# Slice stage: the first tap and the normalised rows move to ScalarE, the B and C convolution moves ahead of the exponential's result, and the first turned weights are copied ahead of the root

## Chip, core and metric

The kernel runs on one core of one Trainium2 chip. The metric is the device time of one execution in microseconds (us). Executions of the same kernel lie within about 0.3% of each other; the runs before the change took 4814.7 to 4831.2 us.

## What is computed

Four blocks are applied one after the other to `x` (128 graphs x 128 nodes x 128 features), each as `x = x + f(layernorm(x))`: a graph convolution with `adj`, a mixture of experts with graph attention as its gate, a second graph convolution (with a leaky slope), and the block that matters here, slices of tokens mixed by a bidirectional state-space model:

```python
def _hydra(u, in_w, conv_w, conv_b, dt_bias, A_log, Dp, fcD_w, norm_w, out_w):
    zxbcdt = u @ in_w.T                       # z, xBC and dt
    ...
    dt = jax.nn.softplus(dt + dt_bias)
    xp = jnp.pad(xBC, ((0, 0), (K - 1, 0), (0, 0)))
    xBC = sum((xp[:, k:k + L, :] * conv_w[:, k] for k in range(K))) + conv_b   # K = 3 taps
    xBC = jax.nn.silu(xBC)
    ...                                       # scan forward and backward over G = 64 slices
    yg = y * jax.nn.silu(z)
    yg = yg * jax.lax.rsqrt(jnp.mean(jnp.square(yg), -1, keepdims=True) + 1e-05) * norm_w
    return yg @ out_w.T
...
sw = jax.nn.softmax((xm @ W_slice.T + b_slice) / temp, axis=-1)
snorm = sw.sum(2)
st = jnp.einsum('bhnc,bhng->bhgc', fx, sw) / (snorm + 1e-05)[..., None]
...
ot = _hydra(st, ...)
out = jnp.einsum('bhgc,bhng->bhnc', ot, sw).transpose(0, 2, 1, 3).reshape(B, N, D_INNER)
return out @ out_w.T + out_b
```

All of it is float32 with 8 heads of width 64.

## The kernel before

The program runs in stages on one core: a first stage (first convolution and the experts' shares), the attention stage (gathers by edge), a short lead stage, and the slice stage, which begins about 2890 us into the span and lasts to its end. Only the slice stage is touched.

The slice stage works in 32 units of four graphs (`QUAD` = 4, so 512 tokens a unit). Each engine has its own program, `unit(q, u, following, convolved, gated)`, written out by hand; `over_units` calls it in a loop of 8 units a turn and writes the last turn out. Engines meet at semaphores only: `done(engine, name, ...)` waits until the named step of this unit (or of its k-th part) has been counted. Within an engine the order in the code is the order of execution, so a wait holds up everything behind it on that engine.

Three pieces of work are interleaved in one unit. The unit's own: TensorE multiplies the slices `uT` by the input weights (`dt`, then B and C into bank 3, then the four blocks of x into banks 1 and 2, then z), VectorE turns `dt` into decays by a series, GpSimd spreads them (`steps_of`), VectorE convolves B and C and x over the slices with three taps (`conv`), ScalarE applies Silu (`bcT`, `xT`), then the scan (`gram`, `scan_f`, `scanT`), `y`, `yg`, the mean square `ms` with its root, the mixing product into `oT`, `z_out` and the sum `out`. Second, the following unit's tokens (`following`): `measure` (mean and variance of the rows of `x_sb`), the root on ScalarE, `normalize` (the rows `xn`), TensorE's turn of them, `logits`, `lower` (minus the maximum), `raise_` (Exp), `softmax` (`sw`), the turned weights `swT` (copied from bank 0 by ScalarE's `keep_swT`), the slices (`slices` on TensorE, `slice_tokens` on VectorE, giving `st`), their turn (`turn_slices`, `keep_stT`), and `widen`, which gives the next `uT`. Third, the second graph convolution of a unit four further on (`convolved`, and `gated` for its expert mixing): `gate`, `measure_mixed`, `g_xs`, `g_sum`, `g_act`, `g_xo`; units 0 to 27 have it.

On TensorE the second half of a unit is: `mix_half(1)`, `turn_weights` 0, `slices` 0, `z_out_of` 0, `turn_weights` 1, `turn_slices` 0, `slices` 1, `z_out_of` 1, `turn_weights` 2, `turn_slices` 1, and so on. `turn_weights` j waits for `swT_ready` of j - 1, since all four use bank 0; `turn_slices` j waits for `st_ready` of j. ScalarE's `weigh` waits for `rms_ready`, VectorE's reciprocal of `ms_root`.

A function of ScalarE is found in a table; where the next function isn't in the one that is loaded, the compiler puts a table load ahead of it. A steady unit has six: for `dt_exp` (Exp), `bcT` (Silu), `kept_part` (Exp), the last part of `zT` (Silu), the first `expo` (Exp) and `ms_root` (Sqrt).

`norm_steps`, `soft_steps` and the like are chains: VectorE increments a semaphore at each link and waits for it before it reads what it just wrote.

Of the kernel before, what the change touches and what calls it, by code (L numbers as in the profile page):

```python
# [1539 lines left out]
def slice_stage(nc, ident, x_in, x_out, t, x1, shares, gates, adj_turned):  # L1540
# [20 lines left out]
    with ExitStack() as ctx:  # L1561
# [193 lines left out]
        inv = sb("inv", [P, QUAD])  # L1755
        xn = sb("xn", [P, QUAD, P])
# [70 lines left out]
        names = ("x_free x_kept_free xo_free root_asked root_ready xn_ready xnT_in_psum xnT_ready logits_in_psum "  # L1827
# [41 lines left out]
        block_of = lambda k, c: bank[k + c // 2][:, (c % 2) * T:(c % 2 + 1) * T]  # L1869

        with nc.Block() as block:
# [288 lines left out]
            def _(act):  # L2160
# [22 lines left out]

                def keep_xnT(q, u):
                    done(act, "xnT_in_psum", q, u)
                    nc.scalar.copy(xnT[:, :, :], bank[1][:, :]).then_inc(s["xnT_ready"], 1)
# [7 lines left out]
                def start(q, u):  # L2194
                    nc.scalar.copy(g_gate[:, :, :], gates[:, LEAD * QUAD:(LEAD + 1) * QUAD, :]).then_inc(s["g_gate_kept"], 1)
                    take_root(q, u)
                    keep_xnT(q, u)
# [7 lines left out]
                def unit(q, u, following, convolved, gated):  # L2205
# [8 lines left out]
                    if convolved:  # L2214
# [4 lines left out]
                        last.then_inc(s["g_xs_ready"], 1)  # L2219
                    done(act, "bc_conv_ready", q, u)  # L2220
                    for c in range(2):
                        last = nc.scalar.activation(bcT[:, c], conv[c * HALF:(c + 1) * HALF, C], ACT.Silu)
                    last.then_inc(s["bcT_ready"], 1)
                    for k in range(2):
# [34 lines left out]
                    if following:  # L2259
                        raise_(*following, 3)  # L2260
                    done(act, "ms_asked", q, u)
                    nc.scalar.activation(ms_root[:, :], ms[:, :], ACT.Sqrt).then_inc(s["ms_root_ready"], 1)
                    if following:
                        keep_swT(*following, 0)
# [20 lines left out]
            def _(dve):  # L2285
# [49 lines left out]
                def normalize(q, u):  # L2335
                    done(dve, "root_ready", q, u)
                    norm_steps.link(nc.vector.reciprocal(inv[:, :], root[:, :]))
                    for j in range(QUAD):
                        last = ts(xn[:, j, 0:P - 1], x_sb[:, u % 2, j, 0:P - 1], mean[:, j:j + 1], inv[:, j:j + 1],
                                  ALU.subtract, ALU.mult)  # L2340
                    last.then_inc(s["xn_ready"], 1)
                    done(dve, "xn_ready", q, u)
                    dve.sem_inc(s["x_free"], 1)
                    norm_steps.end()
# [23 lines left out]
                def start(q, u):  # L2368
# [4 lines left out]
                    normalize(q, u)  # L2373
# [8 lines left out]
                    soft_steps.end()  # L2382

                def unit(q, u, following, convolved, gated):
# [4 lines left out]
                    if convolved:  # L2389
# [11 lines left out]
                        op1=ALU.max).then_inc(s["dt_asked"], 1)  # L2401
                    done(dve, "dt_exp_ready", q, u)
# [22 lines left out]
                    def taps(c):  # L2425
                        if c < C:
                            return (conv[:, c], block_of(1, c).rearrange("p (j g) -> p j g", j=QUAD),
                                    conv_x[:, c], convb_x[:, c:c + 1])
                        return (conv[:, C], bank[3][:, 0:T].rearrange("p (j g) -> p j g", j=QUAD), conv_bc[:, :],
                                convb_bc[:, :])  # L2430

                    def convolve(blocks):
                        for k in range(K):
                            for c in blocks:
                                to, x, tap, b = taps(c)
                                tap_k = tap[:, K - 1 - k:K - k]
                                if k == 0:
                                    last = ts(to, x, tap_k, b, ALU.mult, ALU.add)  # L2438
                                else:
                                    last = stt(out=to[:, :, k:G], in0=x[:, :, 0:G - k], scalar=tap_k,  # L2440
                                               in1=to[:, :, k:G], op0=ALU.mult, op1=ALU.add)
                            if k < K - 1:
                                link(last)
                        return last

                    done(dve, "bc_in_psum", q, u)
                    convolve((C,)).then_inc(s["bc_conv_ready"], 1)
# [22 lines left out]
                    if following:  # L2470
                        normalize(*following)
# [151 lines left out]
```

## Time and profile before

| | |
|---|---|
| median of 3 runs | 4820.93 us (4814.71 to 4831.23) |
| profiled execution | 4848.33 us |
| its span | 4846.6 us |
| slice stage in the span | about 2890 to 4846 us, 32 units |
| busy over the whole span | PE 67%, weight loads 52%, DVE 81%, ACT 36%, POOL 31% |

PE is TensorE's products, DVE VectorE, ACT ScalarE, POOL GpSimd. A row of an engine's order of time has the start in us from the beginning of the span, the length, the engine, the line of the kernel, the operation, what it writes and reads, the shapes, how many instructions are merged in it, and in brackets the idle time before it with what ended it. Instructions of one engine overlap a little, so the step from start to start is somewhat shorter than the length. A row of busy times has the stretch, its length, the busy us (and instructions) of PE, the weight loads, DVE, ACT and POOL, the granted clock of TensorE as a share of full speed, and the share and rate of the DMA.

### The profile page before, as it was taken

How to read it: one execution, taken by the hardware profiler on the slowest of the kernel's cores; microseconds unless marked ns; L12 is line 12 of the kernel's file. 1: busy time of each engine (PE TensorE's matmuls, PEld its weight loads, DVE VectorE, ACT ScalarE, POOL GpSimd, SP SyncE). 2: the span in 40 equal slices, each digit the busy share in tenths (PEclk: the TensorE clock that was granted, in tenths of full speed). 3: DMA queues.
4: the chain of work that ended last, by engine and by line, in shares of the span. 5: the costliest groups of instructions: out<-in, count | busy, mean ns of one | idle time of the engine just before them, and what ended most of it. 6: DMA issues, size and time to landing. Idle time of an engine off the chain costs nothing. (4 is left out here: it accounts for less than half of the span.)

```text
span 4846.6 us, 75959 instructions
## 1 busy us (share of the span) xinstructions
PE 3235.3 (67%) x24126; PEld 2501.2 (52%) x24126; DVE 3946.7 (81%) x10001; ACT 1742.1 (36%) x3288; POOL 1512.1 (31%) x1494
## 2 busy tenths in 40 slices
PE   4898999982222222222222128999999999999999
PEld 3555655551222222222222126777787777777777
DVE  8999999996677777777777746888888888888875
ACT  3555555550111111111111113444454444444543
POOL 1321111100777777777777000111111111111111
PEclk8888888885555555555555557899999999999999
DMA  2221121211111111111111030111111111111100
GB/s 89 70 73 65 61 65 61 72 54 49 12 11 12 11 12 11 11 11 11 11 11 11 21 106 27 44 45 45 45 45 51 45 45 45 44 45 44 34 14 10
DMA packets 279301, 187.55 MB, mean 39 GB/s; under 512 B 85957, under 2 KB 238945, under 8 KB 278778
## 3 DMA queue, kind: packets, MB, share of 16 engines
q1 hardware_dynamic: 235770, 148.38, 10.4%
q0 software_dynamic: 43264, 35.74, 4.4%
q8 instruction: 152, 2.49, 0.2%
q14 instruction: 115, 0.94, 0.1%
HBM read 111.11 MB, written 72.89 MB: 38 GB/s over the span
## 5 line engine op out<-in xcount | busy, mean ns | idle before, releaser
L1050 POOL DMA_INDIRECT att_rows<-table,att_edges x1152 | 1090.0, 946 | 389.2 <-issue 353.8
L1086 PE MATMUL att_sums_ps<-att_msg_parts,att_hot 128*128 128x60 bf16 x1152 | 80.9, 234 | 859.7 <-DVE att_msg_parts L1236 859.7
L1086 PEld LDWEIGHTS att_sums_ps<-att_msg_parts,att_hot 128*128 128x128 bf16 x1152 | 61.6, 125 | 871.4 <-DVE att_msg_parts L1236 871.4
L379 POOL TENSOR_TENSOR one_xo<-one_act_out,one_xo 128x512 f32<-128x512 f32 x32 | 107.0, 3345 | 872.2 <-ACT one_act_out L530 872.2
L408 PEld LDWEIGHTS one_share_ps<-one_w,one_hid 128*128 128x128 f32 x2048 | 295.3, 229 | 115.6 <-issue 115.6
L1175 DVE TENSOR_TENSOR att_hot<-att_const_ps,att_near_f 128x2304 bf16<-128x2304 f32 x129 | 329.9, 2557 | 4.4
L1098 ACT COPY att_hotT<-att_hotT_ps 128x640 bf16<-128x640 bf16 (+1 forms) x258 | 152.3, 642 | 490.2 <-PE att_hotT_ps L1060 490.2
L408 PE MATMUL one_share_ps<-one_w,one_hid 128*128 128x128 f32 x2048 | 323.1, 321 | 0.0
L455 PE MATMUL one_hid_ps<-one_xnT,one_w 128*128 128x512 f32 x512 | 281.5, 688 | 18.3 <-ACT one_hid L547 18.3
L2041 PE MATMUL hy_bank<-hy_uT,hy_in_wT 128*128 128x256 f32 x1024 | 252.3, 404 | 0.0
L2113 PE MATMUL hy_bank<-hy_yg,hy_mix_w 128*128 128x256 f32 x1024 | 247.4, 398 | 1.1 <-DVE hy_yg L2488 1.1
L1928 POOL DMA_DIRECT2D x<-hy_g_xo x28 | 22.3, 797 | 697.9 <-DVE hy_g_xo L2523 697.9
L2033 PE MATMUL hy_bank<-hy_uT,hy_in_wT 128*128 128x256 f32 x1024 | 239.9, 396 | 0.0
L1915 POOL TENSOR_TENSOR hy_steps_of<-hy_either,hy_decay_of 128x512 f32<-128x512 f32 x128 | 129.3, 1037 | 317.7 <-DVE hy_decay_of L2420 317.7
L2113 PEld LDWEIGHTS hy_bank<-hy_yg,hy_mix_w 128*128 128x128 f32 x1024 | 196.6, 195 | 47.8 <-issue 16.1
L2041 PEld LDWEIGHTS hy_bank<-hy_uT,hy_in_wT 128*128 128x128 f32 x1024 | 202.6, 201 | 34.6
L2033 PEld LDWEIGHTS hy_bank<-hy_uT,hy_in_wT 128*128 128x128 f32 x1024 | 199.7, 195 | 35.6
L405 PE MATMUL one_share_ps<-one_b_row,one_ones_row 1*128 1x512 f32 x256 | 163.6, 723 | 57.8 <-ACT one_share L516 30.1
L1108 ACT ACTIVATE att_weight<-att_w_arg 128x36 f32<-128x36 f32 x128 | 29.8, 233 | 467.6 <-DVE att_w_arg L1215 467.6
L547 ACT ACTIVATE one_hid<-one_hid_ps,one_b 128x512 f32<-128x512 f32 x256 | 173.8, 695 | 66.7 <-PE one_hid_ps L455 66.3
L1080 PE MATMUL att_near_ps<-att_near_parts,att_hotT 128*128 128x16 bf16 x1152 | 52.1, 176 | 209.2 <-DVEq L1200 209.2
L1183 DVE TENSOR_TENSOR att_above<-att_rows,att_const_ps 128x576 bf16<-128x576 f32 x128 | 96.5, 754 | 99.8 <-issue 86.8
(475 smaller groups left out, 8883.6 us busy)
## 6 DMA issues: line engine op xcount, KB each, us to landing
shares<-one_share SPq DMA_DIRECT2D x32, 1024.0 KB, 4.2
hy_share<-shares SPq DMA_DIRECT2D x112, 256.0 KB, 2.7
att_rows<-table,att_edges POOLq DMA_INDIRECT x1152, 2.4
one_x<-in_x SPq DMA_DIRECT2D x32, 256.0 KB, 3.3
one_adj<-in_adj SPq DMA_DIRECT2D x32, 256.0 KB, 3.5
adj_turned<-one_adjT SPq DMA_DIRECT2D x32, 256.0 KB, 4.5
x<-one_xo SPq DMA_DIRECT2D x32, 256.0 KB, 2.4
hy_x<-x SPq DMA_DIRECT2D x32, 256.0 KB, 3.2
```

Of the source, the lines that this page charges most:

```text
L405: nc.tensor.matmul(share_ps[:, j % 2].rearrange("p e f -> p (e f)"), ones_row[:, :], b2_row[:, :], start=True, stop=False, skip_group_chec ...
L408: last = nc.tensor.matmul(share_ps[:, j % 2, k // HID], hid[:, k, j * P:(j + 1) * P], w2_sb[:, k // HID, k % HID], start=False, stop=(k % ...
L455: nc.tensor.matmul(hid_ps[:, k % 2], w1_sb[:, k // HID, (k % HID) * P:(k % HID + 1) * P], xnT[:, :, :], start=True, stop=True).then_inc(hi ...
L547: nc.scalar.activation(hid[:, k], hid_ps[:, k % 2], ACT.Gelu, bias=b1_sb[:, k:k + 1]).then_inc(hid_ready, 1)
L1050: nc.gpsimd.indirect_dma_start(out=rows[:, u, t, :], out_offset=None, in_=table, in_offset=bass.IndirectOffsetOnAxis(ap=edges[:, u, 0, t, ...
L1086: last = nc.tensor.matmul(sums_of(u % 2), hot[:, u % 2, t], msg_parts[:, u % 2, t], start=(t == 0), stop=(t == TILES - 1))
L1098: nc.scalar.copy(hotT[:, slot, a:b], hotT_ps[:, k, 0:b - a]).then_inc(hotT_ready, 1)
L1175: tt(hot[:, slot], iota_c.unsqueeze(1).to_broadcast([P, 2 * TILES, P]), near_f[:, slot].rearrange("p k t -> p (k t)").unsqueeze(2).to_broa ...
L1915: last = nc.gpsimd.tensor_tensor(steps_of[:, 2 * pr + b], either[:, :].unsqueeze(1).to_broadcast([P, H, G]), decay_of[:, pr, b].unsqueeze( ...
L2033: last = mm(block_of(1, c), in_wT[:, k, D + c * P:D + (c + 1) * P], uT[:, k, :], start=(k == 0), stop=(k == C - 1))
L2041: last = mm(block_of(4, c), in_wT[:, k, c * P:(c + 1) * P], uT[:, k, :], start=(k == 0), stop=(k == C - 1))
L2113: last = mm(block_of(1, m), mix_w[:, k, m * P:(m + 1) * P], yg[:, k, :], start=(k == 0), stop=(k == C - 1))
```

## The change

Four edits, all in the slice stage:

1. `normalize` goes from VectorE to ScalarE. VectorE keeps the reciprocal and makes `offset` = -mean x inv in a new `scale_rows`, ahead of the B and C convolution in the first half of the unit; ScalarE makes `xn` by four Identity activations with scale and bias behind `g_xs`. `release_rows` (the semaphore that lets `x_sb` be loaded again) stands where `normalize` stood.
2. The first of the three taps of x, with the bias, goes from VectorE to ScalarE (`first_tap`), two blocks at a time, one pair ahead of `bcT` and one behind it. VectorE waits for `x_tapped` and adds the two other taps.
3. VectorE convolves B and C between `dt_abs` and its wait for `dt_exp`, no longer behind `decay_of`.
4. In the second half ScalarE's `keep_swT` 0 goes ahead of the wait for `ms_asked` and of `ms_root`. On VectorE `slice_tokens` 0 goes ahead of the wait for `ms_root`, and `softmax` 3 goes behind the reciprocal of it.

The diff, cut to its core:

```diff
@@ ScalarE @@
+                def normalize(q, u):
+                    done(act, "x_scaled", q, u)
+                    for j in range(QUAD):
+                        last = nc.scalar.activation(xn[:, j, 0:P - 1], x_sb[:, u % 2, j, 0:P - 1], ACT.Identity,
+                                                    scale=inv[:, j:j + 1], bias=offset[:, j:j + 1])
+                    last.then_inc(s["xn_ready"], 1)
+
+                def first_tap(q, u, half):
+                    done(act, "x_in_psum", q, u, half + 1, 2)
+                    for c in (2 * half, 2 * half + 1):
+                        last = nc.scalar.activation(conv[:, c], x_in_of(c), ACT.Identity, scale=conv_x[:, c, K - 1:K],
+                                                    bias=convb_x[:, c:c + 1])
+                    last.then_inc(s["x_tapped"], 1)
...
+                    if following:
+                        normalize(*following)
+                    first_tap(q, u, 0)
                     done(act, "bc_conv_ready", q, u)
                     for c in range(2):
                         last = nc.scalar.activation(bcT[:, c], conv[c * HALF:(c + 1) * HALF, C], ACT.Silu)
                     last.then_inc(s["bcT_ready"], 1)
+                    first_tap(q, u, 1)
...
                     if following:
                         raise_(*following, 3)
+                        keep_swT(*following, 0)
                     done(act, "ms_asked", q, u)
                     nc.scalar.activation(ms_root[:, :], ms[:, :], ACT.Sqrt).then_inc(s["ms_root_ready"], 1)
-                    if following:
-                        keep_swT(*following, 0)
                     weigh(q, u, 0)
@@ VectorE @@
-                def normalize(q, u):
+                def scale_rows(q, u):
                     done(dve, "root_ready", q, u)
                     norm_steps.link(nc.vector.reciprocal(inv[:, :], root[:, :]))
-                    for j in range(QUAD):
-                        last = ts(xn[:, j, 0:P - 1], x_sb[:, u % 2, j, 0:P - 1], mean[:, j:j + 1], inv[:, j:j + 1],
-                                  ALU.subtract, ALU.mult)
-                    last.then_inc(s["xn_ready"], 1)
+                    stt(out=offset[:, :], in0=mean[:, :], scalar=-1.0, in1=inv[:, :], op0=ALU.mult,
+                        op1=ALU.mult).then_inc(s["x_scaled"], 1)
+                    norm_steps.end()
+
+                def release_rows(q, u):
                     done(dve, "xn_ready", q, u)
                     dve.sem_inc(s["x_free"], 1)
-                    norm_steps.end()
...
+                    if following:
+                        scale_rows(*following)
+                    done(dve, "bc_in_psum", q, u)
+                    link(ts(conv[:, C], bc_in, conv_bc[:, K - 1:K], convb_bc[:, :], ALU.mult, ALU.add))
+                    for n in range(1, K):
+                        last = add_tap(conv[:, C], bc_in, conv_bc, n)
+                        if n < K - 1:
+                            link(last)
+                    last.then_inc(s["bc_conv_ready"], 1)
                     done(dve, "dt_exp_ready", q, u)
...
-                    done(dve, "bc_in_psum", q, u)
-                    convolve((C,)).then_inc(s["bc_conv_ready"], 1)
-                    for half in range(2):
-                        done(dve, "x_in_psum", q, u, half + 1, 2)
-                        convolve((2 * half, 2 * half + 1)).then_inc(s["x_conv_ready"], 1)
+                    for half in range(2):
+                        done(dve, "x_tapped", q, u, half + 1, 2)
+                        for n in range(1, K):
+                            for c in (2 * half, 2 * half + 1):
+                                last = add_tap(conv[:, c], x_in_of(c), conv_x[:, c], n)
+                            if n < K - 1:
+                                link(last)
+                        last.then_inc(s["x_conv_ready"], 1)
...
                     if following:
-                        normalize(*following)
+                        release_rows(*following)
...
                     if following:
                         softmax(*following, 2)
-                        softmax(*following, 3)
+                        slice_tokens(*following, 0)
                     done(dve, "ms_root_ready", q, u)
                     nc.vector.reciprocal(rms[:, :], ms_root[:, :]).then_inc(s["rms_ready"], 1)
                     if following:
-                        slice_tokens(*following, 0)
+                        softmax(*following, 3)
```

## Rows read from the trace of the kernel before

**Rows 1.** Busy time by stretch: four units in at the lower clock, and one steady unit.

```profile
3020.00:3080.00 60.00, 59.29 (x427) 47.02 (x426) 50.26 (x131) 26.34 (x43) 7.63 (x8) 0.85 0.15 45
3800.98:3859.57 58.59, 56.61 (x437) 46.55 (x436) 51.69 (x141) 29.00 (x49) 7.63 (x9) 0.95 0.15 46
```

**Rows 2.** List of waits, 2960 to 4790 us: us in total, times, longest.

```profile
DVE hy_summed_out L2539 <- PE hy_bank L2005: 69.7, 30, 5.4
...
PE hy_bank L1960 <- ACT hy_swT L2167: 27.1, 31, 0.9
...
PE hy_bank L2063 <- ACT hy_xT L2226: 16.9, 27, 0.9
...
PE hy_bank L1978 <- DVE hy_st L2323: 9.2, 28, 0.3
...
PE hy_bank L2095 <- issue: 3.0, 5, 1.5
```

**Rows 3.** VectorE in order of time, one unit: start, length, instruction, idle before.

```profile
3811.04 2.59 DVE L2339 TENSOR_SCALAR hy_xn<-hy_x,hy_mean,hy_inv 128x127 f32<-128x127 f32 x4
...
3830.60 0.68 DVE L2314 TENSOR_REDUCE hy_mass<-hy_expo 128x8 f32<-128x512 f32 x1
...
3832.16 0.17 DVE L2511 RECIPROCAL hy_rms<-hy_ms_root 128x4 f32<-128x4 f32 x1
...
3833.23 0.48 DVE L2516 TENSOR_SCALAR hy_g_act<-hy_g_sum,hy_g_slope 128x512 f32<-128x512 f32 x1
...
3835.05 0.16 DVE L2321 TENSOR_SCALAR hy_snorm<-hy_bank 128x4 f32<-128x4 f32 x1 [0.61 <-PE hy_bank L1969]
```

**Rows 4.** ScalarE in order of time, second half of that unit.

```profile
3829.16 0.59 ACT L2258 COPY hy_oT<-hy_bank 128x512 f32<-128x512 f32 x1 [0.76 <-PE hy_bank L2113]
3829.64 0.63 ACT L2163 ACTIVATE hy_expo<-hy_logit 128x512 f32<-128x512 f32 x1
3830.29 1.28 ACT L2262 ACT_TABLE_LOAD   x1
3831.59 0.20 ACT L2262 ACTIVATE hy_ms_root<-hy_ms 128x4 f32<-128x4 f32 x1
3831.70 0.57 ACT L2167 COPY hy_swT<-hy_bank 128x512 f32<-128x512 f32 x1
```

**Rows 5.** TensorE in order of time, second half of that unit.

```profile
3828.96 0.61 PE L1960 MATMUL hy_bank<-ident,hy_sw 128*128 128x128 f32 x4
...
3832.41 0.63 PE L1960 MATMUL hy_bank<-ident,hy_sw 128*128 128x128 f32 x4 [0.89 <-ACT hy_swT L2167]
3833.37 0.67 PE L1978 MATMUL hy_bank<-ident,hy_st 128*128 128x128 f32 x4 [0.33 <-DVE hy_st L2323]
...
3836.41 0.62 PE L1978 MATMUL hy_bank<-ident,hy_st 128*128 128x128 f32 x4
```

**Rows 6.** TensorE in order of time, first half of the next unit.

```profile
3851.70 7.36 PE L2033 MATMUL hy_bank<-hy_uT,hy_in_wT 128*128 128x256 f32 x32
...
3862.97 2.02 PE L2057 MATMUL hy_bank<-hy_steps_of,hy_sum_either 128*64 128x512 f32 x8
3865.65 1.11 PE L2063 MATMUL hy_bank<-ident,hy_xT 128*128 128x128 f32 x8 [0.66 <-ACT hy_xT L2226]
```

**Rows 7.** ScalarE in order of time, first half of the next unit.

```profile
3853.56 1.63 ACT L2217 ACTIVATE hy_g_xs<-hy_mixed,hy_g_offset,hy_g_inv 128x128 f32<-128x128 f32 x4
```

**Rows 8.** VectorE in order of time, first half of the next unit.

```profile
3853.69 0.18 DVE L2403 TENSOR_SCALAR hy_dt_s<-hy_dt_exp 128x32 f32<-128x32 f32 x1 [1.21 <-ACT hy_dt_exp L2212]
...
3857.96 0.54 DVE L2438 TENSOR_SCALAR hy_conv<-hy_bank,hy_conv_bc,hy_convb_bc 128x256 f32<-128x256 f32 x1
...
3859.45 0.99 DVE L2438 TENSOR_SCALAR hy_conv<-hy_bank,hy_conv_x,hy_convb_x 128x256 f32<-128x256 f32 x2
```

**Rows 9.** VectorE in order of time, last unit of the stage.

```profile
4815.51 2.12 DVE L2474 TENSOR_TENSOR hy_scan_f<-hy_scan_f,hy_skip_part 128x512 f32<-128x512 f32 x2 [1.16 <-POOL hy_skip_part L1921]
4817.66 1.29 DVE L2478 TENSOR_TENSOR hy_scanT<-hy_scan_f,hy_kept_part 128x512 f32<-128x512 f32 x2
```

More of the change, by code:

```diff
@@ L1755, in slice_stage @@
         inv = sb("inv", [P, QUAD])
+        offset = sb("offset", [P, QUAD])
         xn = sb("xn", [P, QUAD, P])
@@ L1826, in slice_stage @@
         x_kept_loaded = [sem(f"x_kept_loaded{s}") for s in range(2)]
-        names = ("x_free x_kept_free xo_free root_asked root_ready xn_ready xnT_in_psum xnT_ready logits_in_psum "
+        names = ("x_scaled x_tapped x_free x_kept_free xo_free root_asked root_ready xn_ready xnT_in_psum xnT_ready logits_in_psum "
                  "logit_ready expo_ready sw_ready st_in_psum st_ready stT_in_psum stT_ready u_in_psum uT_ready "
@@ L1869, in slice_stage @@
         block_of = lambda k, c: bank[k + c // 2][:, (c % 2) * T:(c % 2 + 1) * T]
+        x_in_of = lambda c: block_of(1, c).rearrange("p (j g) -> p j g", j=QUAD)
+        bc_in = bank[3][:, 0:T].rearrange("p (j g) -> p j g", j=QUAD)
         with nc.Block() as block:
@@ L2196, in start @@
                     take_root(q, u)
+                    normalize(q, u)
                     keep_xnT(q, u)
@@ L2372, in start @@
                     measure(q, u)
-                    normalize(q, u)
+                    scale_rows(q, u)
+                    release_rows(q, u)
                     soft_steps.unit(q * TURN + u)
@@ L2382, in start, with add_tap @@
                     soft_steps.end()
+                def add_tap(to, x, tap, n):
+                    return stt(out=to[:, :, n:G], in0=x[:, :, 0:G - n], scalar=tap[:, K - 1 - n:K - n],
+                               in1=to[:, :, n:G], op0=ALU.mult, op1=ALU.add)
                 def unit(q, u, following, convolved, gated):
@@ L2423, in unit @@
                     last.then_inc(s["decay_ready"], 1)
[L2425 to L2442, printed above, removed]
-                                link(last)
-                        return last
-                    done(dve, "bc_in_psum", q, u)
-                    convolve((C,)).then_inc(s["bc_conv_ready"], 1)
-                    for half in range(2):
-                        done(dve, "x_in_psum", q, u, half + 1, 2)
-                        convolve((2 * half, 2 * half + 1)).then_inc(s["x_conv_ready"], 1)
+                    for half in range(2):
[4 more added lines that the diff above has]
+                            if n < K - 1:
+                                link(last)
+                        last.then_inc(s["x_conv_ready"], 1)
                     done(dve, "gram_in_psum", q, u)
@@ L2553 @@
 LEAD = R
-STEP_COUNT = 27
+STEP_COUNT = 25
 def program(nc, t, out):
```

## The prediction, made before the result was known

> **What bounds the kernel now.** I first read the busy times of single stretches. The change touches only the slice stage, 32 units of about 58.6 us at the end of the span. In one steady unit TensorE is busy for 56.6 of 58.6 us and VectorE for 51.7; at the lower granted clock (0.85 instead of 0.95) TensorE is busy for 59.3 of 60 us [rows 1]. So TensorE is the bound, and only its idle time can be won. What VectorE is spared counts as far as it ends a wait of TensorE.
>
> The list of waits then tells what TensorE waits for [rows 2]: the copy of the first turned weights, 27.1 us in 31 units; `xT`, 16.9 us in 27; the normalised slices `st`, 9.2 us in 28. Together 53.2 us, about 1.9 us for a unit at clock 0.95 (0.9, 0.7 and 0.3). In the other direction VectorE stands idle for 69.7 us before `summed_out`, behind TensorE, which is the second sign that VectorE isn't the bound at the end of a unit.
>
> Third I read the instructions of the unit from 3801 to 3860 us on three engines, to see what is late next. Times below without their thousands are of this unit: 30.29 is 3830.29. A front half's 53 to 66 is the start of the next unit, 58.6 us further on.
>
> **The second half of a unit: the copy ahead of the root.** Now ScalarE runs: `oT` at 29.16, the last `expo` at 29.64, a table load at 30.29, `ms_root` at 31.59, and only then the first `swT` at 31.70 [rows 4]. TensorE has turned these weights at 28.96, can't start the next turn before 32.41 (0.89 of idle time), and then waits 0.33 for `st` until 33.37; it turns `st` 1 at 36.41 with no wait [rows 5]. After the edit `swT` 0 starts 0.5 behind the last `expo` (the step from `oT` to `expo` is 0.48), and ends before TensorE needs it. `slice_tokens` 0 runs before the last softmax, about 1.5 us sooner. Both waits, 1.2 us, go.
>
> What is late next: `softmax` 3 and the reciprocal have changed sides. Before, the last softmax (30.60 to 32.16) hid the root, which VectorE took up at once at 32.16 [rows 3]. After, nothing is left to hide it, and softmax 3 (1.56), the slope of the convolution `g_act` (from 33.23 to 34.44, which is 35.05 less its idle 0.61) and slice 1 follow the root. The chain, with everything 0.67 earlier since the wait for `xT` is gone (next part): `oT` 28.49, `expo` 28.97, `swT` 29.5 to 30.1, load and start of the root 1.30 (30.29 to 31.59) to 31.4, root 0.20 to 31.6, reciprocal 0.1, softmax 3 to 33.3, `g_act` 1.2 to 34.5, slice 1 another 1.1 (the reciprocal's 32.16 plus 0.1 to TensorE's 33.37 is one such slice), so TensorE turns `st` 1 at 35.6. TensorE without waits would be there at 36.41 - 0.67 - 0.89 - 0.33 = 34.5. So a new wait of 1.1 us stands before `turn_slices` 1, and the unit gains 36.41 - 35.6 = 0.8 us, not 1.9. Behind it VectorE starts slice 1 at 34.5 instead of 35.05 and stays ahead of TensorE as now; its 1.9 us before `summed_out` covers what shifts.
>
> Here a rule of the skill speaks against the change. The profile has a load of 1.28 us beginning 0.02 us after the `expo` before it ends (29.64 + 0.63, 30.29), and the root 0.02 us after the load: 1.30 in all [rows 4]. The Trainium skill (ScalarE: Activation LUTs, section What ACT_TABLE_LOAD costs) says that each switch of set costs a drain of some 1.38 us besides the load. By it the chain would be 1.4 us longer and the unit would lose 0.6 instead of gaining 0.8. I go by the row.
>
> **The first half: taps, rows and the B and C part.** VectorE loses the four subtractions and products of `xn`, 2.59 us [rows 3], and four first taps, 0.99 a pair, so about 2.0 us [rows 8]; it gets one tiny instruction of 0.2 us for `offset`. The convolution of B and C, 1.5 us from 57.96 to 59.45, moves to the front, into the 1.21 us in which VectorE waits for `dt_exp` [rows 8]. After `dt_abs` and `offset`, at 52.8, it has its product (ready at 51.9) and ends at 54.4. So the steps of `dt` start at 54.4 instead of 53.69 and, 57.96 - 53.69 = 4.27 later, `decay_of` is done at 58.65. GpSimd's four products follow; TensorE asks for the first two at 62.97 [rows 6] and for the others a microsecond later, and `skip_part`, two GpSimd products of the same 128x512 shape, held VectorE for 1.16 + 0.8 us in the last unit [rows 9], so four take about 4 us by estimate, the first two until 60.7 and all until 62.7. Hidden, with 1 us to spare.
>
> ScalarE takes four rows of 128 in 1.63 us (as `g_xs`) and two pairs of taps. The nearest rows for a tap are `g_xs` with the same two pointer operands at half the width (0.4 each) and the 128x512 copies (0.59); I take 1.1 us for a pair. From 55.2, where `g_xs` ends [rows 7], that is: rows until 56.8, first taps until 57.9 (TensorE's product of x runs from 51.70 for 7.36 us, so its first half is there at 55.4) [rows 6], table load and `bcT` until 60.0, second taps until 61.1 (their product is ready at 59.0). VectorE adds its two taps to half 0 from 58.65 to 60.4 and to half 1 from 61.1 to 62.8; `xT` is complete at 63.4 instead of 65.6. TensorE is busy with the decay products until 64.99, so its wait of 0.66 before 65.65 is gone [rows 6], with 1.5 us to spare. If the tap pair took twice my value (2.2 us), `xT` would come near 65 and the wait would stay gone or be 0.1; if it took nothing, nothing more would be won. No row shows the Identity function directly after a Silu; were a load of 1.3 needed before it and another after it, `xT` would come at 66 and the 0.67 would stay. The Trainium skill (same page, section Table sets: the hidden batching unit) has Identity in every set, so no load.
>
> Without `xn`, VectorE has nothing to do while GpSimd makes `skip_part`. The last unit of the trace shows that case already: 1.16 us of waiting, then the two additions in 2.12 with the wait for the second half inside, `scanT` at 4817.66, so 3.3 us [rows 9]. Today the same stretch holds `xn`, 2.59, and two additions with nothing to wait for, which take 1.3 as the pair of `scanT` does (so 0.8 of the 2.12 is the inner wait): 3.9 us. So `scanT` comes 0.6 us sooner behind `skip` than today, and TensorE, which asks for it behind products that it has anyway, sees no new wait. In a unit without the work of `following` those 3.3 us lie open already.
>
> **The sum.** 25 units with the convolution at clock 0.95: 25 x 0.8 = 20 us. Three units at 0.85, where TensorE itself is slower and waits only 0.7 in all: the same chain leaves about 0.35 each, 1 us (between 0 and 2). Three units without `g_act`: the chain is 1.2 shorter, so no new wait; 3 x 1.9 plus the 2 us with which they wait before `y` today (listed as issue, 3.0 in all [rows 2]; `xn` stood in that way), 7 us. The last unit 1. Sum 29 us. The profiled execution took 4848.3 us (span 4846.6 and 1.7 around it) and would take 4819; it lies 27 us above the median of the runs, whose units are the same, so the forecast from the median is 4820.9 - 29 = 4792 us.
>
> **Rivals.**
> 1. *All of TensorE's waits go.* For it: all three causes are touched. Against it: the chain behind the root above. If VectorE's chain is 1.1 us shorter than I add up, 53 + 3 + 1 = 57 us go: 4764.
> 2. *The wait only changes place.* The chain from `oT` to `st` 1 has nine links; 0.5 to 0.8 us more in it (a wait of `expo` 3, a later slice 0) and a unit gains 0 to 0.3. Or an `xT` that stays late takes 0.67. Gain 3 to 15 us: 4806 to 4818. TensorE was at 97% anyway, which speaks for it.
> 3. *Slower: the root, no longer hidden, sets the pace.* Place: the table load before `ms_root`. It decides once the chain is more than 0.8 us longer. With one more load of 1.3 in it each of 25 units loses 0.5, three lose 1, and the tail wins 5: 12 + 3 - 5 = 10 us, 4831; at 1.8 longer it is 4844. The rows show loads back to back with the instructions around them, which speaks against it. By the drain of the Trainium skill's page above, 1.38, it would be 4833.
>
> **Numbers.** My forecast (gain of 18 to 42 us) 0.53; rival 1 (more) 0.15; rival 2 0.22; rival 3 0.08; something unseen 0.02. A measurement of this kernel can tell some 0.3%, 14.5 us, from no change. The forecast and rival 1 lie beyond it, and a sixth of rival 2: faster 0.72; same 0.21; slower 0.07. A run with all units at clock 0.85 would gain 31 x 0.35 = 11 us only. Range 4764 to 4814: from rival 1 to the upper part of rival 2; the forecast's own is 4779 to 4803.
>
> **What the profile after would show.** Right: no wait of L2063's transposes for `xT`; none of the second weight turn for `swT`; a wait of about 1.1 us of `turn_slices` 1 for `st`; VectorE idle about 0.6 us before the reciprocal of `ms_root` and about 1 us and more before `skip_part`; steady units of 57.8 us; VectorE's busy time down by 4.4 us in a unit, ScalarE's up by 3.8. Wrong: if TensorE's new wait is under 0.5 us (rival 1) or over 1.9 (rival 3), if a new wait appears before the decay products or before `y`, or if a seventh table load appears in a unit.

## The result, and the profile after

The changed kernel takes 4741.3 us (median of 4 runs, 4739.4 to 4744.1) against 4823.1 before: a ratio of 0.983, 95% interval 0.982 to 0.984, so 82 us or 1.7% faster. The forecast was 29 us, and the range ended at 4764. The direction was right and the size was off by almost a factor of three. Its profiled execution has a span of 4737.9 us.

One steady unit of the profile after, as a row of busy times (columns as in [rows 1]); the unit is 56.08 us long:

```profile
3649.78:3705.86 56.08, 54.97 (x438) 45.81 (x437) 48.45 (x133) 32.22 (x56) 7.62 (x8) 1.00 0.17 48
```

TensorE stands idle for 1.1 us of it. VectorE's 51.7 busy us have become 48.45 (3.2 less; I had said 4.4, but the two additions to `scan_f` now count their inner wait of about 0.8 as busy) and ScalarE's 29.0 have become 32.2. The granted clock is 1.00, not 0.95 or 0.85 as in the rows of before.

TensorE in order of time in that unit (rows that answer to [rows 5, 6]; line numbers are 3 higher than before):

```profile
3665.07 0.66 PE L1963 MATMUL hy_bank<-ident,hy_sw 128*128 128x128 f32 x4
3665.84 0.66 PE L1981 MATMUL hy_bank<-ident,hy_st 128*128 128x128 f32 x4
...
3668.35 0.66 PE L1963 MATMUL hy_bank<-ident,hy_sw 128*128 128x128 f32 x4
3670.00 0.66 PE L1981 MATMUL hy_bank<-ident,hy_st 128*128 128x128 f32 x4 [1.00 <-DVE hy_st L2344]
...
3673.39 0.66 PE L1963 MATMUL hy_bank<-ident,hy_sw 128*128 128x128 f32 x4
3673.89 0.60 PE L1981 MATMUL hy_bank<-ident,hy_st 128*128 128x128 f32 x4
...
3695.93 1.94 PE L2060 MATMUL hy_bank<-hy_steps_of,hy_sum_either 128*64 128x512 f32 x8
3697.80 1.09 PE L2066 MATMUL hy_bank<-ident,hy_xT 128*128 128x128 f32 x8
...
3706.28 1.16 PE L2098 MATMUL hy_bank<-hy_scanT,hy_x_tok 64*64 64x64 f32 x64
```

The second turn of weights (3665.07) has no wait. The first turn of slices has none in brackets, but it starts 0.77 behind (3665.84), where the same pair further down takes 0.50 (3673.39 to 3673.89), so 0.27 of its wait is left. The turn of slices 1 waits 1.00 us for `st`: the new wait, where it was forecast, with its size. The transposes of `xT` (3697.80) follow the decay products with no wait. The products for `y` (3706.28) take 1.16 us; before they took 1.34, which the forecast had not read.

ScalarE in the same unit (answers to [rows 4, 7]):

```profile
3663.31 0.63 ACT L2166 ACTIVATE hy_expo<-hy_logit 128x512 f32<-128x512 f32 x1
3663.84 0.58 ACT L2170 COPY hy_swT<-hy_bank 128x512 f32<-128x512 f32 x1
3664.44 1.28 ACT L2285 ACT_TABLE_LOAD   x1
3665.73 0.21 ACT L2285 ACTIVATE hy_ms_root<-hy_ms 128x4 f32<-128x4 f32 x1
...
3688.55 1.63 ACT L2190 ACTIVATE hy_xn<-hy_x,hy_offset,hy_inv 128x127 f32<-128x127 f32 x4
3690.08 0.99 ACT L2197 ACTIVATE hy_conv<-hy_bank,hy_convb_x,hy_conv_x 128x256 f32<-128x256 f32 x2
...
3692.39 0.84 ACT L2243 ACTIVATE hy_bcT<-hy_conv 64x256 f32<-64x256 f32 x2
3693.26 1.02 ACT L2197 ACTIVATE hy_conv<-hy_bank,hy_convb_x,hy_conv_x 128x256 f32<-128x256 f32 x2
```

The copy of the weights starts 0.53 behind the last `expo`, the load 0.02 behind the copy, the root 1.29 behind the load's start. The Trainium skill (ScalarE: Activation LUTs, What ACT_TABLE_LOAD costs) adds a drain of about 1380 ns to the load at each switch of set; these rows have no room for it, so the measurement speaks against that figure here as it did before. The second pair of taps (3693.26, Identity) follows a Silu directly without a load. The Trainium skill (ScalarE: Activation LUTs, Table sets: the hidden batching unit) has Identity in every set, and the trace agrees. A pair of taps takes 0.99 to 1.02 us; I had taken 1.1.

VectorE (answers to [rows 3, 8, 9]; the row at 3687.61 is its first step behind `dt_exp`):

```profile
3665.97 0.18 DVE L2528 RECIPROCAL hy_rms<-hy_ms_root 128x4 f32<-128x4 f32 x1 [0.18 <-ACT hy_ms_root L2285]
...
3687.61 0.17 DVE L2438 TENSOR_SCALAR hy_dt_s<-hy_dt_exp 128x32 f32<-128x32 f32 x1
...
3702.02 2.12 DVE L2491 TENSOR_TENSOR hy_scan_f<-hy_scan_f,hy_skip_part 128x512 f32<-128x512 f32 x2 [1.16 <-POOL hy_skip_part L1924]
3704.17 1.29 DVE L2495 TENSOR_TENSOR hy_scanT<-hy_scan_f,hy_kept_part 128x512 f32<-128x512 f32 x2
```

It waits 0.18 us for the root (I had 0.6), no longer for `dt_exp`, and 1.16 us for GpSimd's `skip_part`, as the last unit had shown.

The list of waits of TensorE, 2965 to 4620 us, which answers to [rows 2]:

```profile
PE hy_bank L1981 <- DVE hy_st L2344: 28.2, 28, 1.0
...
PE hy_bank L2098 <- issue: 0.8, 2, 0.4
```

`swT` and `xT` are no longer in it.

### The profile page after: what moved, and what is told of

Read it like the earlier page. It is cut to its first block and busy times, and to the rows that moved or that the text cites. A ratio compares the mean times of both kernels' runs of the same rounds, so it can differ in the third digit from the quotient of the medians.

```text
span 4737.9 us, 75943 instructions
## 1 busy us (share of the span) xinstructions
PE 3092.9 (65%) x24126; PEld 2434.8 (51%) x24126; DVE 3844.0 (81%) x9777; ACT 1846.3 (39%) x3544; POOL 1519.2 (32%) x1494
## 5 line engine op out<-in xcount | busy, mean ns | idle before, releaser
L408 PEld LDWEIGHTS one_share_ps<-one_w,one_hid 128*128 128x128 f32 x2048 | 280.6, 220 | 105.3 <-issue 105.3
L408 PE MATMUL one_share_ps<-one_w,one_hid 128*128 128x128 f32 x2048 | 308.5, 313 | 0.0
L455 PE MATMUL one_hid_ps<-one_xnT,one_w 128*128 128x512 f32 x512 | 258.0, 627 | 29.8 <-ACT one_hid L547 29.8
L2116 PE MATMUL hy_bank<-hy_yg,hy_mix_w 128*128 128x256 f32 x1024 | 234.2, 382 | 1.1 <-DVE hy_yg L2505 1.1
L2044 PE MATMUL hy_bank<-hy_uT,hy_in_wT 128*128 128x256 f32 x1024 | 231.9, 379 | 0.0
L2036 PE MATMUL hy_bank<-hy_uT,hy_in_wT 128*128 128x256 f32 x1024 | 227.1, 380 | 0.0
L2036 PEld LDWEIGHTS hy_bank<-hy_uT,hy_in_wT 128*128 128x128 f32 x1024 | 195.6, 191 | 27.0
L405 PE MATMUL one_share_ps<-one_b_row,one_ones_row 1*128 1x512 f32 x256 | 153.7, 681 | 84.0 <-ACT one_share L516 56.2
L2044 PEld LDWEIGHTS hy_bank<-hy_uT,hy_in_wT 128*128 128x128 f32 x1024 | 192.1, 190 | 24.8
```

What stands on the lines that cost most here:

```text
L405: nc.tensor.matmul(share_ps[:, j % 2].rearrange("p e f -> p (e f)"), ones_row[:, :], b2_row[:, :], start=True, stop=False, skip_group_chec ...
L408: last = nc.tensor.matmul(share_ps[:, j % 2, k // HID], hid[:, k, j * P:(j + 1) * P], w2_sb[:, k // HID, k % HID], start=False, stop=(k % ...
L455: nc.tensor.matmul(hid_ps[:, k % 2], w1_sb[:, k // HID, (k % HID) * P:(k % HID + 1) * P], xnT[:, :, :], start=True, stop=True).then_inc(hi ...
L2036: last = mm(block_of(1, c), in_wT[:, k, D + c * P:D + (c + 1) * P], uT[:, k, :], start=(k == 0), stop=(k == C - 1))
L2044: last = mm(block_of(4, c), in_wT[:, k, c * P:(c + 1) * P], uT[:, k, :], start=(k == 0), stop=(k == C - 1))
L2116: last = mm(block_of(1, m), mix_w[:, k, m * P:(m + 1) * P], yg[:, k, :], start=(k == 0), stop=(k == C - 1))
```

## The experiments

Eleven kernels, in three sets; those of a set ran on one chip and were compared with the kernel before on it. The waits are TensorE's, in us, between 2965 and 4620 us of each profile. "Half clock" is the time between 2965 us and the end of the stage in which the trace's clock record stands at 0.50 (1.2 GHz), without the last few us, in which TensorE has finished. Waits and half clock come from one execution of each kernel, so a difference of a few us in them says little.

The medians of the kernel before were 4821.0 (e1 to e4), 4826.0 (e5 to e8) and 4827.6 us (e9 to e11), and 4823.1 for the change. Between kernels of different sets I therefore give the difference of the medians and that of the gains over each one's own kernel before.

| kernel | median | ratio (95%) | `xT` | `swT` | `st` | `y` | half clock |
|---|---|---|---|---|---|---|---|
| e1 before, again | 4820.9 | 1.000 (0.999 to 1.001) | 32.2 | 26.2 | 20.9 | 8.6 | 34 |
| e2 second half only | 4816.9 | 0.999 (0.9975 to 0.9998) | 33.3 | 0 | 28.2 | 4.9 | 89 |
| e3 first half only | 4758.3 | 0.987 (0.985 to 0.988) | 0 | 27.2 | 21.6 | 0.4 | 14 |
| the change | 4741.3 | 0.983 (0.982 to 0.984) | 0 | 0 | 28.2 | 0.8 | 10 |
| e4 softmax 3 first | 4731.2 | 0.981 (0.980 to 0.983) | 0 | 11.0 | 7.6 | 0.8 | 10 |
| e5 B and C only | 4782.3 | 0.991 (0.989 to 0.992) | 0 | 27.2 | 21.8 | 9.4 | 27 |
| e6 rows only | 4830.2 | 1.001 (1.000 to 1.002) | 33.7 | 26.3 | 21.1 | 0 | 61 |
| e7 late `xT` | 4780.1 | 0.991 (0.989 to 0.992) | 16.4 | 0 | 28.9 | 1.2 | 48 |
| e8 slope later | 4731.2 | 0.980 (0.979 to 0.982) | 0 | 0 | 18.6 | 0.8 | 7 |
| e9 taps only | 4773.6 | 0.990 (0.987 to 0.992) | 0 | 27.2 | 22.0 | 2.4 | 20 |
| e10 no work for ScalarE | 4754.6 | 0.985 (0.983 to 0.987) | 0.9 | 0 | 18.4 | 9.7 | 20 |
| e11 convolution last | 4705.6 | 0.975 (0.973 to 0.976) | 0 | 0 | 0 | 0.8 | 7 |

My theory after the result: the mechanism is the forecast's, but its waits were read in an execution at a lower clock than those that were timed (A). The rival: the change itself raises the clock (B). Beside either, stretches at half clock may fall away with the waits (C).

### e1: the kernel before, profiled again

No edit.

> The kernel before, unchanged, profiled once more. Theory A (the profile that the forecast was made from ran at clock 0.85 and 0.95, the executions that were timed ran faster): the slice stage shows clock 1.00, steady units of about 57.8 us instead of 58.6, and TensorE's waits for xT, swT and st are longer than the 1.9 us a unit of the first profile, near 2.5 to 3, since its own work got shorter and VectorE's and ScalarE's did not; median 4815 to 4830. Theory B (the new order itself raises TensorE's granted clock): clock 0.95 and 1.9 us of waits again, median 4815 to 4850. Theory C (short stretches at half clock fall away with the waits): 8 or more stretches at half clock in the slice stage of this kernel against 2 in the changed one, at whichever upper clock.

It took 4820.9 us. One steady unit of its profile, and TensorE's waits:

```profile
3614.89:3673.12 58.23, 55.10 (x436) 45.97 (x437) 51.67 (x141) 28.53 (x48) 7.62 (x8) 1.00 0.16 46
```

```profile
3664.27 1.09 PE L2063 MATMUL hy_bank<-ident,hy_xT 128*128 128x128 f32 x8 [1.15 <-ACT hy_xT L2226]
...
3673.12 1.34 PE L2095 MATMUL hy_bank<-hy_scanT,hy_x_tok 64*64 64x64 f32 x64 [0.29 <-issue]
...
3689.18 0.63 PE L1960 MATMUL hy_bank<-ident,hy_sw 128*128 128x128 f32 x4 [0.94 <-ACT hy_swT L2167]
3690.55 0.66 PE L1978 MATMUL hy_bank<-ident,hy_st 128*128 128x128 f32 x4 [0.74 <-DVE hy_st L2323]
```

```profile
PE hy_bank L2063 <- ACT hy_xT L2226: 32.2, 27, 1.4
...
PE hy_bank L1960 <- ACT hy_swT L2167: 26.2, 28, 0.9
...
PE hy_bank L1978 <- DVE hy_st L2323: 20.9, 28, 0.8
...
PE hy_bank L2095 <- issue: 8.6, 22, 1.5
```

The clock is 1.00 for this kernel as well, so B falls. The timed executions agree: the mean granted clock over a whole execution was 0.744 in the profile that the forecast was read from, and 0.787 to 0.796 in all 29 executions of this kernel in this set, against 0.789 to 0.792 in the four of the change. The unit is 58.23 us long instead of 58.59. TensorE's own work shrank from 56.6 to 55.1 us, and its waits grew from 1.9 to 3.1: `xT` 1.15 instead of 0.66, `st` 0.74 instead of 0.33, `swT` 0.94 instead of 0.89, and 0.29 before `y`. So of the 1.5 us that a faster TensorE saved, 1.15 went into waiting. This is theory A. The rows of before had the same slope in them: TensorE stood idle for 0.7 us of 60 at clock 0.85 and for 2.0 of 58.6 at 0.95 [rows 1]; here it is 3.1 of 58.2 at 1.00.

### e2 and e3: one half each

e2 makes the second-half edit alone:

```diff
                         raise_(*following, 3)
+                        keep_swT(*following, 0)
                     done(act, "ms_asked", q, u)
...
                         softmax(*following, 2)
-                        softmax(*following, 3)
+                        slice_tokens(*following, 0)
                     done(dve, "ms_root_ready", q, u)
```

> Only the second-half edit is made (first turned weights copied ahead of the root, slice 0 ahead of it, softmax 3 behind it); taps, rows and the B and C convolution stay as before. The forecast's sum: the waits for swT and st 0 (1.2 us) go, a new one of 1.0 to 1.1 before the second turn of slices comes, the wait for xT stays; 0.1 to 0.4 us a unit or 3 to 12 us in all, 4811 to 4820. If the second-half edit were the source of the missing 50 us: under 4790. Theory C: the stretches at half clock stay, if the wait for xT in front of the narrow products makes them.

e3 is the change with that edit taken back:

```diff
                         softmax(*following, 2)
-                        slice_tokens(*following, 0)
+                        softmax(*following, 3)
                     done(dve, "ms_root_ready", q, u)
...
                     nc.scalar.activation(ms_root[:, :], ms[:, :], ACT.Sqrt).then_inc(s["ms_root_ready"], 1)
+                    if following:
+                        keep_swT(*following, 0)
```

> Only the first-half edits are made; the order around the root is as before. The forecast's sum: the wait for xT goes (0.7 us a unit, 20 us) and the waits for swT and st stay: 4800. Theory A: at clock 1.00 the wait for xT is 1.2 us or more and scanT comes late for y too, so 1.5 us or more a unit go, 45 to 65 us, 4760 to 4775. Theory C: most of the stretches at half clock are gone, with some 1.7 us each.

The first half is worth 63 us alone, as A had it (45 to 65). The second half is worth 4 alone; on top of the first it is worth 17 by the medians (4758.3 to 4741.3) and 19 by the gains. In e2 the waits of the table are 22 us shorter than in e1, but its profiled execution spends 55 us more at half clock, which costs about 27. (It took 4823.0 us, near the top of e2's ten, 4804.7 to 4826.4, so the typical one probably had less of it.) In order of time, with the row of busy times for the first stretch:

```profile
3620.25 1.09 PE L2063 MATMUL hy_bank<-ident,hy_xT 128*128 128x128 f32 x8 [1.23 <-ACT hy_xT L2226]
3621.18 2.37 PE L2068 MATMUL hy_bank<-hy_skip_w,hy_xT 128*128 128x8 f32 x16
3623.40 2.06 PE L2076 MATMUL hy_bank<-hy_g_adjT,hy_g_xs 128*128 128x128 f32 x8
3625.24 5.55 PE L2041 MATMUL hy_bank<-hy_uT,hy_in_wT 128*128 128x256 f32 x16
...
3680.87 1.09 PE L2063 MATMUL hy_bank<-ident,hy_xT 128*128 128x128 f32 x8 [1.15 <-ACT hy_xT L2226]
3681.80 1.85 PE L2068 MATMUL hy_bank<-hy_skip_w,hy_xT 128*128 128x8 f32 x16
3683.51 1.83 PE L2076 MATMUL hy_bank<-hy_g_adjT,hy_g_xs 128*128 128x128 f32 x8
3685.13 4.63 PE L2041 MATMUL hy_bank<-hy_uT,hy_in_wT 128*128 128x256 f32 x16
```

```profile
3621.18:3630.64 9.46, 9.46 (x43) 8.47 (x42) 8.47 (x15) 4.71 (x7) 2.04 (x2) 0.64 0.28 83
```

e1 has the same products at clock 1.00:

```profile
3665.20 1.85 PE L2068 MATMUL hy_bank<-hy_skip_w,hy_xT 128*128 128x8 f32 x16
3666.91 1.14 PE L2076 MATMUL hy_bank<-hy_g_adjT,hy_g_xs 128*128 128x128 f32 x8
3667.88 3.62 PE L2041 MATMUL hy_bank<-hy_uT,hy_in_wT 128*128 128x256 f32 x16
```

After e2's wait of 1.23 us for `xT` the products behind it run at a mean clock of 0.64: skip 2.37 instead of 1.85, then 2.06 instead of 1.14, z 5.55 instead of 3.62, so 3.4 us lost with 6.8 us at half clock. In the next unit 1.7 us are lost with 3.4.

### e5, e6, e9: the three first-half edits one by one

```diff
# e5: on the kernel before
                         op1=ALU.max).then_inc(s["dt_asked"], 1)
+                    done(dve, "bc_in_psum", q, u)
+                    convolve((C,)).then_inc(s["bc_conv_ready"], 1)
                     done(dve, "dt_exp_ready", q, u)
# e6: on the kernel before
                     if following:
-                        normalize(*following)        # VectorE, behind skip
+                        release_rows(*following)
...
+                        scale_rows(*following)       # VectorE, behind dt_abs
...
+                        normalize(*following)        # ScalarE, behind g_xs
# e9: on the kernel before, the B and C part stays behind decay_of
+                    first_tap(q, u, 0)               # ScalarE, ahead of bcT
...
+                    first_tap(q, u, 1)               # ScalarE, behind bcT
```

> Only the B and C convolution moves ahead of the wait for dt_exp; taps, rows and the second half are as before. At clock 1.00 the kernel before waits 1.2 us a unit for xT, and VectorE waits 1.21 us for dt_exp. Theory A1 (VectorE's chain from dt_abs to xT is what counts, and any 1.2 us taken from it end the wait): wait for xT near 0.1, stretches at half clock mostly gone, 35 to 45 us, about 4780. Theory A2 (the work moved to ScalarE is needed): less than 10 us gained.

> Only the normalised rows go to ScalarE (with offset on VectorE). It can't touch the wait for xT (a little worse, 0.2 us for offset), and it ends the wait before y (0.3 to 0.6 us) and the stretched y products (1.34 instead of 1.16): by sums 0.4 to 0.6 us a unit less the 0.2, 5 to 15 us gained, 4806 to 4816; the stretches at half clock stay and may grow in number, as they did where only the second half was changed, which would cost up to 25 us: 4800 to 4840. If the rows are the source of the missing gain: under 4790.

> Only the first tap of x goes to ScalarE; the B and C convolution stays behind decay_of and the rows stay on VectorE. If the edits overlap (each takes about 1.2 us or more from the one chain from dt_abs to xT): the wait for xT (1.2 us) is gone here too although the B and C part was not moved, some 30 to 45 us gained, about 4785. If the tap's hand-over from ScalarE is late: the wait for xT stays over 0.5 us and 4805 or more.

Moving the B and C part alone gives 44 us, the taps alone 54 (more than the 30 to 45 expected), and each of them ends the whole wait for `xT`. Together with the rows they give 63, not 98: they take from the same 1.2 us of one chain, and the second finds no wait left. The rows alone give nothing (0.1% slower): the wait before `y` goes, as expected, and the time at half clock rises by 27 us, half of which is lost.

e5 also tells something of the half clock. Its wait for `xT` is gone, and yet its trace has four stretches at half clock behind the waits for `swT` and `st`, 13.7 of its 27 us. One of them:

```profile
3679.47 0.63 PE L1960 MATMUL hy_bank<-ident,hy_sw 128*128 128x128 f32 x4 [0.94 <-ACT hy_swT L2167]
3680.85 0.86 PE L1978 MATMUL hy_bank<-ident,hy_st 128*128 128x128 f32 x4 [0.76 <-DVE hy_st L2323]
3681.50 1.91 PE L1969 MATMUL hy_bank<-hy_xn,hy_sw 128*128 128x128 f32 x8
```

The slices at 3681.50 take 1.91 us; at clock 1.00 they take 1.06. e9 has three such stretches and e6 two.

### e7: is the wait for `xT` what brings the half clock?

```diff
                     for half in range(2):
+                        if half:
+                            for k in range(4):
+                                nc.vector.tensor_reduce(idle_out[:, k:k + 1], in_wT[:, 0, 0:QUAD * P], AX_X, ALU.add)
                         done(dve, "x_tapped", q, u, half + 1, 2)
```

> The changed kernel with four reductions over 512 columns (2.4 us) on VectorE ahead of its taps of the second half of x; their result isn't used. xT then comes about 1.3 us after TensorE asks for it. If a wait for xT costs only itself: 31 x 1.3 = 40 us, 4781. If it also brings back the half-clock stretches behind it (Theory C): 8 or more stretches of 3.4 to 6.8 us in the slice stage, each with 1.7 us for 3.4, so 4795 to 4830.

```profile
PE hy_bank L1982 <- DVE hy_st L2345: 28.9, 28, 1.3
...
PE hy_bank L2067 <- ACT hy_xT L2249: 16.4, 28, 1.2
```

The wait came out at 0.6 us a unit (16.4 in all), not 1.3; VectorE had been waiting 0.43 us for ScalarE's second taps at that place, and a part of the 2.4 fell into that. The kernel is 39 us slower than the change by the medians, 36 by the gains. The time alone would fit the expectation of a wait that costs only itself (4781), but the wait was half of what that sum took. As measured it explains 16; the time at half clock went from 10 to 48 us, in eleven stretches, and half of that is 19. Eight of the eleven begin behind a wait for `xT`, two where the loop turns, one in the last unit. So a wait at this place does bring the half clock back. In e3 the waits for `swT` and `st`, 1.7 us a unit in the second half, stand untouched, and TensorE is at half clock only where the loop turns. That isn't a rule of the place, as the same waits are followed by half clock in e5, e6 and e9. It is a matter of how often: behind 5 of 27 waits for `xT` in e1 and 8 of 28 here, behind 4 of some 28 pairs of waits for `swT` and `st` in e5, 3 in e9, 2 in e6 and none in e1 and e3, with pairs of about the same length. What decides it wasn't tried.

### e4, e8, e10, e11: what the new wait costs, and a faster version

e4 puts softmax 3 back ahead of the reciprocal and slice 1 right behind it; e8 moves only the slope:

```diff
# e4
                         slice_tokens(*following, 0)
+                        softmax(*following, 3)
                     done(dve, "ms_root_ready", q, u)
                     nc.vector.reciprocal(rms[:, :], ms_root[:, :]).then_inc(s["rms_ready"], 1)
                     if following:
-                        softmax(*following, 3)
+                        slice_tokens(*following, 1)
# e8
+                    if following:
+                        slice_tokens(*following, 1)
                     if convolved:
                         done(dve, "g_sum_taken", q, u)
                         conv_steps.link(ts(g_act[:, :, :], g_sum[:, :, :], 0.0, g_slope[:, 0:1], ALU.min, ALU.mult))
```

> The changed kernel with VectorE's second half in another order: softmax 2, slice 0, softmax 3, then the reciprocal of the root, slice 1, and the slope of the convolution behind slice 1 instead of ahead of it. By the chain of the forecast st 1 is then ready before TensorE asks for it: the 1.0 us wait before the second turn of slices goes in 28 units, 20 to 28 us, 4713 to 4722. If another wait takes its place (the weights' second copy waits for the later reciprocal): within 8 us of 4741.

> The changed kernel with the slope of the convolution (g_act) behind slice 1 instead of ahead of it, softmax 3 still behind the root. The chain from the root to st 1 gets 1.2 us shorter, so the wait of 1.0 before the second turn of slices goes and the second copied weights aren't later as in the run with softmax 3 first. VectorE's total work is the same, so st 3 comes 0.4 to 0.6 late, as there. 0.4 to 0.6 us a unit in 27 units: 4724 to 4731. If no wait takes its place: 4714.

```profile
3663.49 0.63 PE L1963 MATMUL hy_bank<-ident,hy_sw 128*128 128x128 f32 x4 [0.36 <-ACT hy_swT L2170]
...
3671.79 0.66 PE L1981 MATMUL hy_bank<-ident,hy_st 128*128 128x128 f32 x4 [0.39 <-DVE hy_st L2344]
```

```profile
PE hy_bank L1981 <- DVE hy_st L2344: 18.6, 54, 0.5
```

Both are 10 us faster than the change by the medians (8 and 13 by the gains), less than the 20 to 28 of the chain alone. In e4 the second copy of weights comes 0.36 late, since `weigh` 0 stands ahead of it and waits for the reciprocal, and `st` 3 comes 0.39 late. In e8 two waits for `st`, 0.3 and 0.4, remain. I took that to mean that VectorE's work between `yg` and slice 3 is now longer than TensorE's; e11 bears it out.

e10 takes e5, the second-half edit and e8's move, with taps and rows left on VectorE:

```diff
# e10: on e5
                         raise_(*following, 3)
+                        keep_swT(*following, 0)
...
                         softmax(*following, 2)
-                        softmax(*following, 3)
+                        slice_tokens(*following, 0)
                     done(dve, "ms_root_ready", q, u)
...
-                        slice_tokens(*following, 0)
+                        softmax(*following, 3)
...
+                        slice_tokens(*following, 1)  # ahead of g_act
```

> No work moves to ScalarE: only the B and C convolution ahead of dt_exp, the second-half order of the change, and the slope behind slice 1; taps and rows stay on VectorE. If the waits of TensorE set the time and not VectorE's total: 4822 less xT 32, swT 26, st 21 plus new st waits of about 10 to 19, plus 10 for stretches at half clock: 4755 to 4775. If moving the 4.4 us of VectorE work is needed for the second half: 4790 or more.

It takes 4754.6 us: 73 us gained without any work for ScalarE, against 82 by the change. Its profile has 9.7 us of waits before `y`, which the rows on ScalarE had ended, and 10 us more at half clock than the change's.

e11 is e8 with the second convolution's end out of the way:

```diff
-                    if convolved:                    # g_act and g_xo, between softmax 3 and slice 2
-                        done(dve, "g_sum_taken", q, u)
...
                     if following:
                         slice_tokens(*following, 3)
                         soft_steps.end()
+                    if convolved:
+                        done(dve, "g_sum_taken", q, u)
...
+                        tt(g_xo[:, :, :], g_act[:, :, :], mixed[:, u % 2], ALU.add).then_inc(s["g_done"], 1)
```

> The changed kernel with g_act and g_xo behind slice 3 instead of between softmax 3 and slice 2, so st 1, 2 and 3 come 1.9 us sooner each. With the slope alone moved, waits for st of 0.3 and 0.4 us stayed in 27 units. If they go and nothing takes their place: 15 to 20 us under that run, 4711 to 4717. If the work only shifts to the end of the unit and VectorE (1.6 us ahead there now) falls behind TensorE at summed_out: 4725 to 4731.

```profile
2965.00:4560.00 1595.00, 1586.35 (x12600) 1327.67 (x12600) 1387.78 (x3790) 928.87 (x1607) 219.75 (x231) 1.00 0.16 46
```

```profile
PE hy_bank L2028 <- issue: 3.3, 2, 1.7
...
PE hy_bank L2060 <- POOL hy_steps_of L1918: 1.2, 2, 0.9
...
PE hy_bank L2098 <- issue: 0.8, 2, 0.4
```

It takes 4705.6 us, 2.5% less than before; that is 36 us less than the change by the medians, 40 by the gains, and more than I had expected. TensorE is busy for 1586.4 of 1595 us; what waits are left are at the turns of the loop. Only here is TensorE the bound of the whole stage.

## Why the prediction missed

Right, by its own steps: the wait for `swT` goes, and that for `st` 0 but for 0.27 us (TensorE's rows after). The new wait before the turn of slices 1 was summed at 1.1 us and measured 1.00. The wait for `xT` goes, with 1.1 us to spare (1.5 forecast). `dt` starts later and no wait for the decays comes. `skip_part` is awaited for 1.16 us and nobody is delayed. A unit still has six table loads. The wait for the root is smaller than forecast, 0.18.

The step that failed is the size of what can be won: "TensorE is the bound, and only its idle time can be won", with 1.9 us of idle time a unit. That was read at clock 0.95, in an execution of 4848 us. I noted that it was 27 us above the median of the runs and then wrote that their "units are the same". They aren't. At clock 1.00 the waits are 3.1 us a unit (e1), since VectorE's and ScalarE's work, which ended them, hardly got shorter with TensorE's: VectorE is busy for 51.7 us of a unit at either clock. The term of the first half was set at 0.67 us a unit and measures 1.76 (unit of 56.47 us in e3 against 58.23): 1.15 for `xT`, 0.29 before `y`, 0.18 by which the `y` products are longer (1.34 instead of 1.16, read as a wait for their second half), and about 0.14 that no row names. The second half gives 0.94 for `swT` and 0.74 for `st`, less the new 1.00 and the 0.27 left, so 0.4 (the forecast had 0.1 there: 1.2 less 1.1). Together 2.15 us a unit, 58.23 to 56.08, and 67 us in 31 units.

The second miss is a term that wasn't in the sum: 34 us at half clock against 10, of which each us costs half a us, 12 us. Together 79 us; the two profiles at clock 1.00 differ by 76 and the medians by 82. This term could have been read before the forecast. The trace that it was made from has 41 us at half clock from 2965 us on, in eleven stretches, eight of them behind a wait for `xT`. One shows in the products that follow [rows 6], against the same products a unit earlier:

```profile
3809.73 1.15 PE L2076 MATMUL hy_bank<-hy_g_adjT,hy_g_xs 128*128 128x128 f32 x8
...
3868.32 1.78 PE L2076 MATMUL hy_bank<-hy_g_adjT,hy_g_xs 128*128 128x128 f32 x8
```

A slip of the sum changes nothing: the three units without `g_act` come to 3 x 1.9 plus 2, 7.7 us, and were entered as 7.

The only sentence of the forecast on the clock looked to the wrong side: it had all units at 0.85 gaining less, and none at 1.00 gaining more. Rival 1, all waits gone, was priced at 57 us from the same rows. At clock 1.00 all waits gone, with most of the half clock, is worth 122 us, as e11 shows.

Open: why e2 and e6, which each take away waits of TensorE, spend more time at half clock than the kernel before. The runs show that most of it stands behind the wait for `xT` and goes with that wait, that some can come behind the waits for `swT` and `st` instead, and not what decides it from unit to unit.

## What to carry to other kernels

Compare the profiled execution with the median, and the granted clock with 1.00, before a wait of TensorE is priced: where another engine ends it, most of what a faster TensorE saves goes into the wait (here 1.15 of 1.5 us), and a TensorE that is busy for 97% at a reduced clock need not be the bound. Edits that shorten the same chain don't add up; the cheapest of them (here an independent piece of work moved into an idle 1.2 us of VectorE) may give most of it. When a wait is moved rather than ended, look for what stands between it and its releaser and isn't urgent: moving `g_act` and `g_xo` was worth another 36 to 40 us. And a wait of TensorE can cost more than itself, so count the time at half clock before and after.

## What the runs showed of the hardware

The same kernel ran its first profile at clocks of 0.85 and 0.95 and its second at 1.00, with 4848 and 4815 us. Waits of TensorE of 0.4 to 1.4 us for `xT` were followed, in some units, by stretches of 3.4 or 6.8 us at half clock, each 3.4 us of which lengthened the products in it by 1.7 us. Pairs of waits of 0.9 to 1.1 us for `swT` and 0.8 to 0.9 us for `st`, one right behind the other, were followed by such a stretch of 3.4 us in e5 (four times), e9 (three) and e6 (two), and in no unit of e1 and e3, whose pairs are of 0.9 and 0.7 to 0.8 us. A wait can also hide in a row without brackets: the step from start to start was 0.77 instead of 0.50 us, and a group of products took 1.34 instead of 1.16.
